# Last layer of an eight-layer kernel: one batch through all experts unsorted, seven batches sorted

## The diff under test

Batch 5 (`WHOLE3`) is not sorted. Its gate is worked out as before up to the choice; then `share_out` makes for every row and expert a share (the score times the layer's gate, or zero), and the batch goes through all eight experts from its transposed rows on the core (`whole`, `whole_hidden`, `down`, `whole_sum`); each expert's result times its share is added to x where it lies. The other seven batches are sorted, in 14 + 7 = 21 tiles. `WHOLE_AT3` gives the slots of the eight experts' four steps, which stand among the gate steps of batches 6 and 7 and behind them; `GATE_SLOTS3` becomes 44. Experts 0 and 1 use Tanh, as silu(g) = g (tanh(g/2) + 1) / 2, with the half put into the share, the others Silu. On GpSimd the deviations of batches 6 and 7 (slots 25 and 28) stand ahead of batch 4's scatters, which move from slot 24 to 29. Batch 7's rows on VectorE and both transposes move up; batches 6 and 7 use other banks of PSUM. The table of tiles is cut into three parts at slots 35, 36 and 38. SP fetches the eight experts' matrices in order ahead of the table's, each after the down product that frees its buffer. At the end seven batches are added, and batch 5's half of its load is left out.

```diff
-TILES3 = B * S * K3 // S + NE3 - 1
+WHOLE3 = B - 3
+SORTED3 = [b for b in range(B) if b != WHOLE3]
+TILES3 = len(SORTED3) * S * K3 // S + NE3 - 1
+STEPS3 = NE3 + TILES3
...
@@ -3248,25 +3251,44 @@
 GATE3 = {
     "stats":   (0, 4, 8, 12, 16, 20, 24, 28),
     "rstd":    (1, 5, 9, 13, 17, 21, 25, 28),
-    "rows":    (2, 6, 10, 14, 18, 22, 26, 29),
-    "turn":    (7, 13, 16, 17, 19, 23, 28, 30),
-    "turned":  (7, 13, 16, 17, 19, 24, 28, 30),
-    "logits":  (8, 14, 17, 18, 20, 25, 29, 31),
-    "biggest": (8, 14, 17, 18, 20, 25, 29, 31),
-    "exp":     (8, 15, 18, 19, 21, 26, 30, 32),
+    "rows":    (2, 6, 10, 14, 18, 22, 29, 29),
+    "turn":    (7, 13, 16, 17, 19, 23, 28, 28),
+    "turned":  (7, 13, 16, 17, 19, 24, 28, 28),
+    "logits":  (8, 14, 17, 18, 20, 25, 28, 31),
+    "biggest": (8, 14, 17, 18, 20, 25, 30, 31),
+    "exp":     (8, 15, 18, 19, 21, 26, 29, 31),
     "choose":  (9, 16, 18, 20, 21, 26, 30, 32),
-    "rank":    (11, 17, 19, 21, 22, 27, 31, 33),
-    "place":   (12, 18, 20, 21, 23, 28, 31, 33),
-    "scatter": (13, 18, 20, 22, 24, 28, 32, 34),
+    "rank":    (11, 17, 19, 21, 22, None, 30, 34),
+    "place":   (12, 18, 20, 21, 23, None, 31, 34),
+    "scatter": (13, 18, 20, 22, 29, None, 32, 35),
 }
-GATE_SLOTS3 = 35
-GATE_BANK3 = (MISC + 1, MISC + 1, SMAX0, SMAX0 + 1, SMAX0, SMAX0 + 1, SMAX0, SMAX0 + 1)
+WHOLE_AT3 = {
+    "up":     (27, 29, 31, 33, 35, 37, 39, 41),
+    "hidden": (29, 31, 33, 35, 37, 39, 41, 43),
+    "down":   (32, 34, 36, 38, 40, 42, 43, None),
+    "sum":    (34, 36, 38, 40, 42, None, None, None),
+}
+BY_TANH = 2
+TABLE_AT3 = 35, 36, 38
+GATE_SLOTS3 = 44
+GATE_BANK3 = (MISC + 1, MISC + 1, SMAX0, SMAX0 + 1, SMAX0, SMAX0 + 1, MISC, OUT0)
+TURNED_IN = (0, 1, 0, 1, 0, 1, 0, 0)
...
     def load_back(eng, q):
-        eng.dma_start(returned(q), homes[:, q * PAIR3:(q + 1) * PAIR3]).then_inc(back_in[q].sem, 16)
+        first, last = (PAIR3 // 2 if 2 * q == WHOLE3 else 0), (PAIR3 // 2 if 2 * q + 1 == WHOLE3 else PAIR3)
+        eng.dma_start(returned(q)[:, first:last], homes[:, q * PAIR3 + first:q * PAIR3 + last]).then_inc(back_in[q].sem, 16)
...
-        def fetch_weights(j):
+        def fetch_expert(e):
+            i = e % WEIGHT_SLOTS
+            if e >= WEIGHT_SLOTS:
+                sp.wait_ge(tile["down"].sem, tile["down"].after(0, e - WEIGHT_SLOTS + 1))
+            sp.dma_start(t["w"][i], experts[e]).then_inc(weights_in[i].sem, 16)
+
+        def fetch_weights(q):
+            j = NE3 + q
             i = j % WEIGHT_SLOTS
-            e = sp.value_load(t["table"][0:1, 1, j:j + 1], min_val=0, max_val=NE3 - 1)
-            if j >= WEIGHT_SLOTS:
-                sp.wait_ge(tile["down"].sem, tile["down"].after(0, j - WEIGHT_SLOTS + 1))
+            e = sp.value_load(t["table"][0:1, 1, q:q + 1], min_val=0, max_val=NE3 - 1)
+            sp.wait_ge(tile["down"].sem, tile["down"].after(0, j - WEIGHT_SLOTS + 1))
             sp.dma_start(t["w"][i], experts[bass.ds(e, 1)].rearrange("e p n -> p (e n)")).then_inc(weights_in[i].sem, 16)
...
+        fetch_expert(0)
+        fetch_expert(1)
+        sp.wait_ge(weights_free.sem, weights_free.after(B - 1))
+        for e in range(2, NE3):
+            fetch_expert(e)
         sp.wait_ge(table.sem, table.after(0))
         fetch_weights(0)
         fetch_weights(1)
...
+        def share_out(b):
+            u = b % 2
+            step(nc.vector.tensor_tensor(t["which"][:, u], t["nth"][:, u, :, 0:K3].unsqueeze(3).broadcast_to([P, T, K3, NE3]),
+                                         t["each"][:].unsqueeze(1).unsqueeze(1).broadcast_to([P, T, K3, NE3]), ALU.is_equal))
+            step(nc.vector.scalar_tensor_tensor(t["share"][:], t["top"][:, u, :, 0:K3], tg, t["tot"][:].unsqueeze(2).broadcast_to([P, T, K3]), ALU.mult, ALU.mult))
+            step(nc.vector.tensor_tensor(t["parts"][:], t["which"][:, u], t["share"][:].unsqueeze(3).broadcast_to([P, T, K3, NE3]), ALU.mult))
+            step(nc.vector.tensor_tensor(t["shares"][:], t["parts"][:, :, 0], t["parts"][:, :, 1], ALU.add))
+            step(nc.vector.tensor_scalar(t["shares"][:, :, 0:BY_TANH], t["shares"][:, :, 0:BY_TANH], 0.5, None, ALU.mult))
+
...
+        def whole_hidden(e):
+            dve.wait_ge(tile["g"].sem, tile["g"].after(0, e + 1))
+            gated_by = t["g"][e % 2]
+            if e >= 2:
+                dve.wait_ge(tile["down"].sem, tile["down"].after(0, e - 1))
+            if e < BY_TANH:
+                gated_by = t["hT"][e % 2]
+                step(nc.vector.scalar_tensor_tensor(gated_by, t["g"][e % 2], 1.0, K.PS[:, 2 * (e % 2), :], ALU.add, ALU.mult))
+            nc.vector.tensor_tensor(t["hT"][e % 2], K.PS[:, 2 * (e % 2) + 1, :], gated_by, ALU.mult).then_inc(tile["h"].sem, 1)
+
+        def whole_sum(e):
+            x = K.X[:, WHOLE3 * S:(WHOLE3 + 1) * S].rearrange("p (n d) -> p n d", d=D)
+            dve.wait_ge(tile["down"].sem, tile["down"].after(0, e + 1))
+            if e:
+                dve.wait_ge(tile["y"].sem, tile["y"].after(0, e))
+            for k in range(T):
+                ins = nc.vector.scalar_tensor_tensor(x[:, k], K.PS[:, OUT0 + e % 2, k * D:(k + 1) * D], t["shares"][:, k, e:e + 1], x[:, k], ALU.mult, ALU.add)
+            ins.then_inc(tile["y"].sem, 1)
+
+        def hidden(q):
+            j = NE3 + q
...
-                choose(b)
+                if b == WHOLE3:
+                    share_out(b)
+                else:
+                    choose(b)
...
-            yield
-        tile_table()
-        for j in range(TILES3):
-            hidden(j)
-            if j:
-                weighted(j - 1)
+            for e in whole_at(slot, "sum"):
+                whole_sum(e)
+            if slot == TABLE_AT3[0]:
+                tile_starts()
+            if slot == TABLE_AT3[1]:
+                tiles_started()
+            if slot == TABLE_AT3[2]:
+                tile_numbers()
+            for e in whole_at(slot, "hidden"):
+                whole_hidden(e)
+            yield
+        whole_sum(NE3 - 3)
+        whole_sum(NE3 - 2)
+        for q in range(TILES3):
+            hidden(q)
+            if q:
+                weighted(q - 1)
+            else:
+                whole_sum(NE3 - 1)
         weighted(TILES3 - 1)
         for b in range(B):
+            if b == WHOLE3:
+                continue
...
             i = b % SORT_SLOTS
             if b >= SORT_SLOTS:
                 pool.wait_ge(first_scattered.sem, first_scattered.after(0))
+            if b == WHOLE3:
+                return
             nc.gpsimd.tensor_copy(t["rows"][i][:, :, :, D + 1].bitcast(U32), t["home"][:, b * T:(b + 1) * T]).then_inc(s["ids"].sem, 1)
...
+        def whole(e):
+            act.wait_ge(tile["up"].sem, tile["up"].after(0, e + 1))
+            how = dict(scale=0.5) if e < BY_TANH else {}
+            nc.scalar.activation(t["g"][e % 2], K.PS[:, 2 * (e % 2), :], ACT.Tanh if e < BY_TANH else ACT.Silu, **how).then_inc(tile["g"].sem, 1)
...
                 act.wait_ge(s["turned"].sem, s["turned"].after(b))
-                nc.scalar.activation(t["rowsT"][:, b % 2], K.PS[:, GATE_BANK3[b], 0:S], ACT.Copy).then_inc(s["rowsT"].sem, 1)
+                if TURNED_IN[b] != b % 2:
+                    act.wait_ge(s["logits"].sem, s["logits"].after(b - 1))
+                nc.scalar.activation(t["rowsT"][:, TURNED_IN[b]], gate_ps(b, 0, S), ACT.Copy).then_inc(s["rowsT"].sem, 1)
...
+                if b == B - 1:
+                    nc.scalar.activation(t["nm"][:, 0, 0:1], K.eps5[:, 0:1], ACT.Silu)
+            for e in whole_at(slot, "up"):
+                whole(e)
             yield
...
+        def products_up(j, rowsT):
+            i = j % WEIGHT_SLOTS
+            pe.wait_ge(weights_in[i].sem, weights_in[i].after(0, 16 * (j // WEIGHT_SLOTS + 1)))
+            if j >= 2:
+                pe.wait_ge(tile["h"].sem, tile["h"].after(0, j - 1))
+            for k in range(2):
+                for c in range(CE3):
+                    mm = nc.tensor.matmul(K.PS[:, 2 * (j % 2) + k, c * S:(c + 1) * S], t["w"][i][:, k * HE3 + c * P:k * HE3 + (c + 1) * P], rowsT,
+                                          start=True, stop=True)
+            mm.then_inc(tile["up"].sem, 1)
+
+        def up(q):
+            pe.wait_ge(tile["inT"].sem, tile["inT"].after(0, q + 1))
+            products_up(NE3 + q, t["inT"][q % 2])
+
+        def down(j):
+            i = j % WEIGHT_SLOTS
+            pe.wait_ge(tile["h"].sem, tile["h"].after(0, j + 1))
+            if j >= 2:
+                pe.wait_ge(tile["y"].sem, tile["y"].after(0, j - 1))
+            else:
+                pe.wait_ge(rows_done.sem, rows_done.after(B - 2 + j))
+                pe.wait_ge(s["e"].sem, s["e"].after(B - 1))
+            for k in range(T):
+                for c in range(CE3):
+                    mm = nc.tensor.matmul(K.PS[:, OUT0 + j % 2, k * D:(k + 1) * D], t["hT"][j % 2][:, c * S + k * P:c * S + (k + 1) * P],
```

(35 more changed lines are left out.)

113 lines of the change are left out of this document (51 added, 62 removed).

## What the kernel has to compute

```python
E, K, D, H = (8, 2, 128, 256)
def _L3_ffn_ref(hidden_states, gate_w, w1, w2, w3):
    x = hidden_states.reshape(-1, D)
    scores = jax.nn.softmax(x @ gate_w.T, axis=-1)
    top_scores, sel = jax.lax.top_k(scores, K)
    ...                      # rows sorted by their expert
    he = jax.nn.silu(xm @ w1[e]) * (xm @ w3[e])
    out = out + he @ w2[e]   # each expert on its rows
    weighted = y * scores_sorted[:, None]
    out = jnp.zeros((N, D), x.dtype).at[tok_sorted].add(weighted)
x = x + jnp.tanh(g_ffn[3]) * _L3_ffn_ref(_layernorm(x, axis=-1), ...)
```

## Where the time went without the edit

| what | us |
|---|---|
| runs of the kernel, median of 3 | 1282.57 |
| lowest and highest of the runs | 1273.52, 1282.88 |
| the profiled execution, its own time | 1265.82 |
| its span | 1264.0 |

### One profiled run, no edit

The page is one execution under the profiler, slowest core; times in us unless marked ns, Lnnn a source line. Parts: engine busy times, 40 slices in busy tenths (PEclk is TensorE's granted clock), DMA queues, the critical chain, the costliest instruction groups (busy, mean ns, idle before and its releaser), DMA issues.

```text
span 1264.0 us, 24281 instructions
## 1 busy us (share of the span) xinstructions
PE 1094.6 (87%) x8745; PEld 713.7 (56%) x8745; DVE 733.5 (58%) x2377; ACT 586.9 (46%) x1243; POOL 653.8 (52%) x1228
## 2 busy tenths in 40 slices
PE   8999564889999996999997989998998979983893
PEld 3444222357777873455544934553787747662793
DVE  6888388356555326787643449885555544445243
ACT  2788554354555443667531316887322345531231
POOL 5453383686655358655141645543223378647363
PEclk9999978999999995799857999998999989995897
DMA  4000290000000002000003589000100000001673
GB/s 140 20 2 2 38 110 1 1 2 1 1 1 1 2 1 74 2 2 2 2 26 121 169 146 160 12 2 1 49 1 1 1 1 1 2 22 55 187 227 131
DMA packets 54875, 54.21 MB, mean 43 GB/s; under 512 B 9787, under 2 KB 45905, under 8 KB 54758
## 3 DMA queue, kind: packets, MB, share of 16 engines
q1 hardware_dynamic: 49702, 44.75, 16.4%
q0 software_dynamic: 3712, 6.35, 1.5%
q10 hardware_dynamic: 1344, 1.57, 0.3%
HBM read 31.99 MB, written 21.97 MB: 43 GB/s over the span
## 4 chain that ended last, share of the span: by engine, by line
PE 57%; POOL 9%; DVE 6%; issue 5%; ACT 3%; DMA 2%; SPq 0%; POOLq 0%; DVEq 0%
PE banks L2782 5%; PE banks L1561 4%; PE banks L1507 3%; POOL f_returned_rows L3588 3%; PE banks L1531 3%; PE banks L2808 3%; PE banks L577 2%; PE banks L538 2%; PE banks L1543 2%; PE banks L1992 2%; PE banks L3153 2%; PE banks L2515 2%; PE banks L1970 2%; PE banks L592 2%; PE banks L2526 2%
## 5 line engine op out<-in xcount | busy, mean ns | idle before, releaser
L552 DVE TENSOR_REDUCE x_minus_max<-banks 128x2 f32<-128x512 f32 x256 | 167.2, 686 | 24.9 <-PE banks L538 23.3
L560 ACT ACTIVATE x_probs<-banks 128x512 f32<-128x512 f32 x256 | 145.4, 597 | 47.0 <-PE banks L544 44.8
L1857 DVE CUSTOM_DVE_ANT_0 x_work<-banks,hide_later_keys 128x128 f32<-128x128 f32 (+1 forms) x256 | 80.1, 352 | 29.9 <-PE banks L1970 28.4
L538 PE MATMUL banks<-x_kT,x_qT 32*128 32x256 bf16 x512 | 87.8, 275 | 8.6 <-DVE x_minus_max L552 5.3
L1901 ACT ACTIVATE x_work<-banks 128x384 f32<-128x384 f32 x128 | 62.6, 495 | 58.6 <-PE banks L1976 58.0
L544 PE MATMUL banks<-x_qT,x_kT 32*128 32x256 bf16 x512 | 85.0, 276 | 3.0 <-ACT x_probs L560 2.9
L1274 DVE TENSOR_REDUCE x_minus_max<-banks 128x2 f32<-128x512 f32 x64 | 43.2, 686 | 56.8 <-PE banks L1531 56.8
L577 PE MATMUL banks<-x_probs,x_v_with_ones 128*32 128x256 f32 x1024 | 69.4, 389 | 0.7 <-ACT x_probs L560 0.7
L538 PEld LDWEIGHTS banks<-x_kT,x_qT 32*128 32x128 bf16 x512 | 27.0, 92 | 69.9 <-DVE x_minus_max L552 37.1
L1561 PEld LDWEIGHTS banks<-x_v_with_one,x_probs 128*128 128x128 f32 x512 | 60.4, 192 | 5.6 <-issue 5.6
L3588 POOL DMA_INDIRECT f_returned_rows<-f_tile_out,f_tile_rows x46 | 45.3, 984 | 33.9 <-issue 19.0
(11 more groups left out here) (617 smaller groups left out, 3033.3 us busy)
## 6 DMA issues: line engine op xcount, KB each, us to landing
f_sorted_rows<-f_row_without_home SPq DMA_DIRECT2D x10, 845.0 KB, 19.4
w_f_moe<-in_f_experts SPq DMA_DIRECT2D x11, 578.0 KB, 3.8
f_sorted_rows<-f_row_without_home SPq DMA_DIRECT2D x5, 903.0 KB, 20.0
y_resident<-in_f_w SPq DMA_DIRECT2D x10, 384.0 KB, 3.7
f_tile_rows<-f_sorted_rows SPq DMA_DIRECT2D x23, 130.0 KB, 2.6
w_f_wg<-in_f_w SPq DMA_DIRECT2D x5, 384.0 KB
w_f_wu<-in_f_w SPq DMA_DIRECT2D x4, 384.0 KB, 3.6
w_f_wd<-in_f_w SPq DMA_DIRECT2D x4, 384.0 KB, 3.7
```

The lines of the kernel that those rows point to most:

```text
L538: mm = nc.tensor.matmul(K.PS[:, SMAX0 + m % 2, t * S:(t + 1) * S], h["qT"][r, c % 3, g, t * P:(t + 1) * P], h["kT"][r, c % 3, g, :], start ...
L552: K.nc.vector.tensor_reduce(h["nm"][:, b % 2, :, n], K.PS[:, SMAX0 + n % 2, :].rearrange("p (t n) -> p t n", t=T), AX_X, ALU.max, negate=T ...
L560: K.nc.scalar.activation(h["p"][:, n % (2 * HG)], K.PS[:, ST0 + n % 2, :], ACT.Exp).then_inc(s["p"].sem, 1)
L1857: ins = nc.vector.tensor_tensor_reduce(unused[:, m % 2, t, 0:w], K.PS[:, TOP + m % 2, t * P:t * P + w], hide[:, t, 0:w], -1.0, -HIDE, ALU. ...
```

## On the chip

The kernel now needs 0.7% less time.

| | runs | median us | lowest to highest |
|---|---|---|---|
| before | 20 | 1272.87 | 1266.76 to 1286.54 |
| changed | 20 | 1262.80 | 1255.92 to 1274.94 |

The ratio is 0.993, with a 95% interval of 0.9906 to 0.9954: 8.9 us of 1272.87, between 5.9 and 12.0. The forecast gain was 9.5 us. Ratios leave out runs more than 1.5% above the fastest of their own kernel, medians are of all runs, so the two can differ by some us. The profiled executions have spans of 1264.0 and 1255.0 us.

A forecast was written before the change was run, and what follows sets the result against it. GpSimd's scatters bound the stretch before the sorted tiles, TensorE the tile loop. Tiles 5.7, tail 1.2 and start 2.6 sum to 9.5 us: 1282.57 to 1273.1 us, range 1260 to 1284.

The forecast's parts named there:

- Two tiles: Sorted tile loop: 21 tiles for 23 at 2.84 us each, TensorE-bound, saves 5.7 us.
- The tail: End of the kernel: seven batches of adds, not eight, 0.8 us, and a smaller load, 0.4; together 1.2 us.
- the forecast's 0.4: Load of returned rows at the end: 7/8 of the bytes saves 0.4 us, bounds 0 and 0.6.
- The start: First sorted down product 2.6 us earlier: 1.5 from the first tile's warm clock, the rest from scatters; at most 8.0.
- batch 7's rank: TensorE's gate step behind down 0 and up 3: could run at 1157.8, runs at 1160.2.
- last scatter: GpSimd's last scatter starts at 1165.6, 3.0 us earlier than 1168.59 and 3.5 short of the bound.
- first rows asked for: SP's queue: rows stand behind two tiles' matrices waiting for down 3 and 4; issued from 1170.9, landing at 1173.1.
- 3.3 us given away: GpSimd's queue: deviations first make batch 4's scatters start at 1148.2 instead of 1144.91, priced as 3.3 us lost.
- The clock: TensorE in the gates' stretch: first three up groups at half clock, 3.4 us each, full from about 1158.
- Rival 1: Dense work hidden entirely, clock recovers with up 1, GpSimd never waits: 15.1 us gained, 1267.5; chance 0.18.
- Rival 3: Nothing gained at the start, eaten by VectorE's work or SP's waits: 6.9 us gained, 1275.7; chance 0.20.
- Rival 2: TensorE's clock stays at half in dense work: first sorted down 14.4 us late, 7.5 net slower, 1290; chance 0.12.

The follow-up runs named there:

- the run with 23 tiles: Changed kernel with two tiles of padding put back in the loop, dense work kept: ratio 0.9991 to the kernel before, median 1268.30 us.
- the run with the rows first: Changed kernel with SP asking for rows of tiles 0 and 1 ahead of tile 1's matrix: ratio 0.9881 to the kernel before, median 1255.24 us.
- the pair's run: Changed kernel with up 1 directly behind up 0, ahead of the transposes of batches 6 and 7: ratio 0.9973 to the kernel before.
- the one with hold, pair and rows: Changed kernel with eight useless products before batch 3's choice, up 1 behind up 0, first rows ahead of tile 1's matrix: 0.9910 to the kernel before.
- pair with rows first: Changed kernel with up 1 directly behind up 0 and SP's first rows ahead of tile 1's matrix: ratio 0.9909 to the kernel before.
- the clock up and rows first: Changed kernel with useless products before batch 3's choice, up 1 and 2 early, third Tanh expert, rows before tile 1's matrix: 0.9872 to the kernel before.
- the thin run: Changed kernel with batch 5's dense up and down products over a quarter of their columns: one execution, 1273.14 us, no ratio.

## Looking back

### Why the prediction was right, and where it wasn't

**Two tiles, 5.7 us.** Right: 5.69 measured in the loop, 2.84 us a tile, at full clock and TensorE-bound in both; the run with 23 tiles takes 61.01 us for it, the kernel before 61.02.

**The tail, 1.2 us.** 0.7 measured. The eighth batch's adds were worth the 0.8 forecast. The load gained nothing: 4.96 us in the chain against 4.75. No run shows the forecast's 0.4 for it. It was put on the wrong load: the adds begin when batches 0 and 1 are in, and that load is as large as before. The halved one, the third, did land 1.0 us sooner after its asking (7.17 to 6.18), where nobody waits. So the lower bound of 0 was the right value, and that most of the 4.75 us is latency isn't shown by any run.

**The start, 2.6 us.** 1.5 measured, inside the bounds. That the trace has the first sorted down product at 1178.81, where the forecast has 1178.8, is luck: 1.1 us of it is A. The forecast's own steps, moved 1.1 us ahead with A, against the trace:

| step | forecast - 1.1 | measured |
|---|---|---|
| batch 4's first scatter | 1147.1 | 1146.88 |
| batch 6's first scatter (gap about 2) | 1154.1 | 1153.76 (2.03) |
| clock back | 1156.9 | in 1157 to 1158 |
| batch 7's rank | 1159.1 | 1159.66 |
| last scatter | 1164.5 | 1165.28 |
| first rows asked for | 1169.8 | 1170.13 |
| rows there, first transpose | 1172.0 | 1173.29 |
| first sorted down product | 1177.7 | 1178.81 |

Two terms were mis-sized. Batch 7's rank comes 0.6 us late, though up 2 ends early (1156.58, forecast 1156.9): down 0 and up 3 between them took 3.08 us. The forecast left 2.2 for them (1158.0 to 1160.2), less than the 2.62 of its own prices, and down 0 ran mostly at half clock. One scatter then took 1.41 us. And the rows need 3.2 us from the asking to the first transpose, behind two matrices in the same queue, where I took 2.2; the run with the rows first puts 1.2 us on that place. That SP's queue would matter, the forecast said; it took the wait for down 4 to be the whole price, which is 0.2 us (1168.94 where a turn of 1.2 behind 1167.57 would be 1168.8), and not the matrices' own turn. "3.3 us given away" by GpSimd's order was the wrong word: put back, the start came 3.4 us later.

**The clock.** The forecast needed it to come back at the end of the third up group, and it did, 1.0 us behind it. The reason was wrong: it was said to return after some 3.4 us of unbroken products, as in the old first tile (by the mean of 0.66 in the earlier trace rows 3.2 us, from 1176.18 to 1179.4), and here it didn't in 15 us with TensorE busy for 14.34. The run with 23 tiles, whose records are the same up to the tile loop, had it back at A + 3. The start moves by 3.3 us with that, more than the forecast gain of 2.6, so the closeness of the size is partly luck of the profiled execution. Over many executions the two kernels lie 5.5 us apart by the medians and 7.8 by the ratios. If each kept the clock of its trace, it would be 2.4, so neither seems bound to it; the intervals would allow a few us more or less. The Trainium skill (TensorE: Matmul & The Clock Gate, HAM oscillation) has the rate fall in bursts with waits between them. The traces agree where gaps opened: A + 10 in the pair's run and in the one with hold, pair and rows, at the end of waits of 2.47 and 2.45 us, and A - 4.3, 1.4 us behind the wait of 1.47 us. Why the clock comes back at A + 3 in one execution and at A + 16 in another is open. Four executions have the same code up to the loop but for SP's order: in the two of the changed kernel the fall is at A - 4.3 and the return at A + 16, in those with 23 tiles and with the rows first the fall is at A - 4.0 and the return at A + 3 and A + 10. In these four the fall's place against the code goes with the return; elsewhere it doesn't always (pair with rows first: A - 4.4, and back at A + 6), and no run holds all else still.

**The rivals.** Rival 1, dense work hidden, didn't happen: GpSimd waited 4.9 us. Even with the clock up and rows first, the start gained 6.3 us (38.93 - 32.63), near its 8.0. Rival 3 has nothing from the start and 6.9 us in all. The runs don't exclude it, since their interval of 5.9 to 12.0 holds both it and the forecast; the traces speak against it, with the start 1.5 and, in the second execution, 1.6 us sooner than in the one trace of the kernel before. Rival 2 happened in the thin run only: half clock to the first sorted tile, 2.5 us later than before in place of 14.4, as thin up groups take half as long.

**The total.** 9.5 us forecast, 8.9 measured by the ratio; 9.0 between the two spans, of which 1.1 is A. The forecast time of 1273.1 was 10.3 us above the median of 1262.80, and 9.7 of that is the median of three runs from which I subtracted, 1282.57 against 1272.87 of 20.
